# First attention of a two-layer gated attention and mixture-of-experts program: where the expert weights are split, how the softmax is evaluated, and when the values are computed

**Trace summary.** How to read it: one execution, slowest core, us unless ns; L and a number is a source line. 1 busy time by engine, 2 the same in 40 slices (tenths; PEclk the granted TensorE clock), 3 DMA queues, 4 the chain that set the end, 5 groups by cost and what they waited for, 6 DMA issues and landing times. The chain is left out here.

```text
span 1563.8 us, 30547 instructions
## 1 busy us (share of the span) xinstructions
PE 1317.8 (84%) x9756; PEld 983.7 (63%) x9757; DVE 975.7 (62%) x2085; ACT 654.9 (42%) x1979; POOL 652.6 (42%) x651
## 2 busy tenths in 40 slices
PE   6787409899999969799999970079999999999995
PEld 2566408799999945588888860035556655666554
DVE  1887605655555546588888869855666566655650
ACT  1876303433233325588888842023333333323220
POOL 1367744666666651154454433031422243223313
PEclk8655559999999976899999995589999999999998
DMA  4544213643333341001011021032333333232212
GB/s 130 202 143 144 80 25 72 128 62 63 65 64 61 63 101 35 1 22 34 27 34 34 28 68 54 0 136 85 84 75 87 89 77 84 67 108 31 38 14 27
DMA packets 75077, 107.14 MB, mean 69 GB/s; under 512 B 20278, under 2 KB 66876, under 8 KB 71932
## 3 DMA queue, kind: packets, MB, share of 16 engines
q0 software_dynamic: 29312, 37.31, 14.9%
q1 hardware_dynamic: 44700, 68.62, 13.4%
q10 hardware_dynamic: 992, 0.27, 0.1%
HBM read 69.65 MB, written 36.52 MB: 68 GB/s over the span
## 5 line engine op out<-in xcount | busy, mean ns | idle before, releaser
L1699 POOL DMA_INDIRECT out_x<-yo,gidx x64 | 101.5, 1586 | 338.8 <-ACT yo L1779 324.2
L1810 DVE SCALAR_TENSOR_TENSOR hid<-psU,sil 128x512 f32<-128x512 f32 x128 | 88.5, 691 | 188.5 <-ACT sil L1768 186.1
L906 POOL DMA_INDIRECT x_rows<-yo,tabs x78 | 125.1, 1604 | 109.0 <-ACT yo L973 91.4
L1768 ACT ACTIVATE sil<-psG 128x512 f32<-128x512 f32 x128 | 76.4, 597 | 205.3 <-PE psU L115 197.4
L1351 ACT ACTIVATE pr<-psS,mx 128x77 f32<-128x77 f32 x512 | 158.3, 343 | 6.2 <-DVE mx L1482 4.4
L113 PE MATMUL psYb<-W1h,hh 128*128 128x256 f16 x512 | 139.6, 273 | 1.8 <-ACT yo L1779 1.8
L115 PE MATMUL psYb<-W1h,hl 128*128 128x256 f16 x512 | 139.6, 273 | 0.0
L114 PE MATMUL psYb<-W1l,hh 128*128 128x256 f16 x512 | 139.6, 273 | 0.0
L1001 DVE SCALAR_TENSOR_TENSOR hid<-psU,sil 128x512 f32<-128x512 f32 x78 | 53.8, 690 | 128.2 <-ACT sil L964 128.2
L1351 ACT ACTIVATION_READ_ACCUMULATOR pr<-psS,mx 128x1 f32 x512 | 115.1, 225 | 0.0
L113 PE MATMUL psG<-gxh,W1h 128*128 128x512 f16 x256 | 97.9, 382 | 6.4 <-DVE gxl L1801 5.4
(11 more groups left out here) (316 smaller groups left out, 4143.9 us busy)
## 6 DMA issues: line engine op xcount, KB each, us to landing
w1s<-in_w SPq DMA_DIRECT2D x16, 1536.0 KB, 6.4
stage<-in_w SPq DMA_DIRECT2D x8, 1536.0 KB
X<-in_x SPq DMA_DIRECT2D x8, 512.0 KB, 8.9
n_rows<-xc SPq DMA_DIRECT2D x8, 512.0 KB
x_rows<-X SPq DMA_DIRECT2D x8, 512.0 KB
X<-x_rows SPq DMA_DIRECT2D x8, 512.0 KB
out_x<-X SPq DMA_DIRECT2D x32, 128.0 KB, 1.7
n_rows<-xn SPq DMA_DIRECT2D x32, 128.0 KB, 1.8
```

The costliest lines, as they stand in the source:

```text
L906: pool.indirect_dma_start(x1_rows[:, :], bass.IndirectOffsetOnAxis(tabs[:, j, n, 0:1], 0), yo[:, par, n, :], None, compute_op=ALU.add).the ...
L1699: pool.indirect_dma_start(out_rows[:, :], bass.IndirectOffsetOnAxis(gidx[:, half, col:col + 1], 0), yo1[:, j % 2, n, :], None, compute_op= ...
L1768: act.activation(sil1[:, f % 2, :], psG1[f % 2][:], ACT.Silu, scale=1.0 / (SX * SW)).then_inc(d_sil, 1)
L1810: dve.scalar_tensor_tensor(hid1[:, f % 2, :], psU1[f % 2][:], SH / (SX * SW), sil1[:, f % 2, :], ALU.mult, ALU.mult).then_inc(d_hid, 1)
```

**Starting point.**

- median of three runs: 1564.45 us (1563.13 to 1567.84)
- profiled execution: 1565.53 us, span 1563.8 us
- TensorE busy: 1317.8 us (84%)
- VectorE busy: 975.7 us (62%)
- ScalarE busy: 654.9 us (42%)
- GpSimd busy: 652.6 us (42%)

**Computes.**

```python
x = x + tanh(g_xattn[0]) * attention(layernorm(x), ctx, ctx, Wq, bq, Wk, bk, Wv, bv)   # x: (4, 1024, 256), ctx: (4, 77, 192), one head of 256
x = x + tanh(g_ffn[0]) * experts_top2(layernorm(x), gate_w, w1, w2, w3)                # 8 experts, 256 -> 512 -> 256
x = x + tanh(g_xattn[1]) * attention16(layernorm(x), ctx, ...)
x = x + tanh(g_ffn[1]) * experts_choice(layernorm(x), ...)

def attention(query, key, value, Wq, bq, Wk, bk, Wv, bv):
    q, k, v = query @ Wq + bq, key @ Wk + bk, value @ Wv + bv
    return softmax(q @ k.T) @ v
```

**Patch.** It has four parts.

- The weights: ScalarE scaled `stage` in place in one pass and wrote `Wh` in a second; then VectorE and GpSimd each subtracted one half for `Wl`. Now ScalarE writes `Wh` in one pass that includes the scale, and VectorE makes both halves of `Wl` from the unscaled `stage`. GpSimd does none of it. The next load waits for both of VectorE's halves.
- The softmax: VectorE subtracted the row maximum from the scores, ScalarE took one exponential over the group, and VectorE summed it. Now VectorE makes a small negated and scaled maximum, and ScalarE takes one exponential for each of the four tiles, straight from PSUM, with that as its bias and the row sums from its accumulator.
- The setup: the values were fp32 matmuls ahead of the first scores. Now context and value weights are split into fp16 halves, held in the second half of `stage`, and the values are fp16 matmuls behind the first scores. The first group's statistics and normalisation are issued ahead of the rest of the setup.
- The orders and lags of the steps are new on all four engines. Two scratch tiles now lie in others.

```diff
+def after_first(fn):
+
+    def run(g, par):
+        if g > 0:
+            fn(g, par)
+    return run
...
+        halves0 = stage[:, 1, 2 * NKEY:].bitcast(F16)
+        ctxs = [halves0[:, n * 2 * NKEY:(n + 1) * 2 * NKEY].rearrange("p (k n) -> p k n", k=2) for n in range(2)]
+        wvs = [halves0[:, 4 * NKEY + n * 2 * D:4 * NKEY + (n + 1) * 2 * D].rearrange("p (k n) -> p k n", k=2) for n in range(2)]
...
-        PE0_ORDER = [("transposes_in", 1), ("logits", 4), ("transpose_probs", 2), ("transposes_out", 3),
-                     ("attend", 2), ("ranks", 4), ("scores", 1)]
-        ACT0_ORDER = [("normalise_out", 3), ("values_high", 1), ("gap_exp", 4), ("probs_high", 2),
-                      ("normalise_in", 0), ("weights_scale", 2), ("high_out", 3), ("weights_high", 2), ("exps", 1),
-                      ("high_in", 0)]
-        DVE0_ORDER = [("largest", 2), ("subtract", 2), ("weight_second", 5), ("add_base", 5), ("own_ranks", 5),
-                      ("own_rows", 5), ("shift_out", 3), ("values_low", 2), ("stats_in", 0), ("low_in", 1),
-                      ("place", 5), ("top_logits", 4), ("gap", 4), ("top_experts", 4), ("share_sum", 4),
-                      ("top_floats", 4), ("shift_in", 0), ("one_hot", 4), ("probs_low", 2), ("sums", 2),
-                      ("reciprocals", 2), ("chosen", 4), ("factors", 2), ("share", 4), ("weights_low", 3),
-                      ("residual", 2), ("stats_out", 2), ("weight_first", 4)]
-        POOL0_ORDER = [("rstd_out", 3), ("weights_low", 3), ("rstd_in", 0), ("scatter", 5)]
+        PE0_ORDER = [("ranks", 5), ("transpose_probs", 2), ("logits", 4), ("scores", 1), ("transposes_out", 3),
+                     ("attend", 2), ("transposes_in", 0)]
+        ACT0_ORDER = [("normalise_out", 3), ("gap_exp", 4), ("normalise_in", 0), ("high_out", 3), ("exps", 1),
+                      ("values_high", 1), ("weights_high", 2), ("high_in", 0), ("probs_high", 1)]
+        DVE0_ORDER = [("stats_in", 0), ("chosen", 5), ("residual", 3), ("reciprocals", 2), ("stats_out", 3),
+                      ("add_base", 5), ("low_in", 1), ("values_low", 2), ("own_ranks", 5), ("weight_second", 5),
+                      ("own_rows", 5), ("place", 5), ("shift_out", 3), ("weights_low1", 4), ("top_logits", 4),
+                      ("shift_in", 0), ("gap", 4), ("probs_low", 2), ("share_sum", 4), ("top_experts", 4),
+                      ("factors", 2), ("largest", 1), ("share", 4), ("maxima", 1), ("top_floats", 4),
+                      ("weight_first", 4), ("weights_low0", 3), ("one_hot", 4)]
+        POOL0_ORDER = [("rstd_out", 3), ("rstd_in", 0), ("scatter", 5)]
...
-                    wait(sp, s_wl, g - 1)
-                    wait(sp, s_wp, g - 1)
+                    wait(sp, s_wl, 2 * (g - 1))
                     sp.dma_start(stage[:, par, :], a["w0"][g]).then_inc(s_ws[par], 16)
...
-                def weights_low(g, par):
-                    pool.wait_ge(s_wh, g + 1)
-                    pool.tensor_tensor(Wl[:, bass.ds(g * W0E + HW, HW)], stage[:, par, HW:], Wh[:, bass.ds(g * W0E + HW, HW)],
-                                       ALU.subtract).then_inc(s_wp, 1)
...
+                act.wait_ge(s_w2, W2_ALL)
+                for m in range(KD):
+                    act.wait_ge(s_setpe, m + 1)
+                    act.activation(KT[:, m, :], psT[:, m, 0:NKEY], ACT.Identity, bias=bks[:, m:m + 1]).then_inc(s_setact, 1)
+                normalise(0)(0, 0)
+                for k, rows in enumerate((P, DC - P)):
+                    act.activation(ctxs[0][0:rows, k, :], ctxT[0:rows, k, :], ACT.Copy, scale=SC)
+                    act.activation(wvs[0][0:rows, k, :], wv[0:rows, k, :], ACT.Copy, scale=SW)
+                act.activation(bvh[:], bvs[:], ACT.Copy, scale=SW).then_inc(s_cv, 1)
+                for m in range(KD):
+                    act.wait_ge(s_setpe, 3 + m)
+                    act.activation(Mh[:, m, :], (psS, psP)[m][:, 0:NKEY], ACT.Copy, scale=SM).then_inc(s_setact, 1)
+                act.wait_ge(s_setpe, 5)
+                act.activation(c0h[:], psL[0:1, 0:NKEY], ACT.Copy, scale=SX * SM).then_inc(s_setact, 1)
+                act.activation(th[:], th[:], ACT.Tanh).then_inc(s_setact, 1)
...
-                def weights_scale(g, par):
+                def weights_high(g, par):
                     act.wait_ge(s_ws[par], 16 * (g // 2) + 16)
-                    act.activation(stage[:, par, :], stage[:, par, :], ACT.Copy, scale=SW).then_inc(s_we, 1)
-
-                def weights_high(g, par):
-                    act.wait_ge(s_we, g + 1)
-                    act.activation(Wh[:, bass.ds(g * W0E, W0E)], stage[:, par, :], ACT.Copy).then_inc(s_wh, 1)
+                    act.activation(Wh[:, bass.ds(g * W0E, W0E)], stage[:, par, :], ACT.Copy, scale=SW).then_inc(s_wh, 1)
 
                 def exps(g, par):
                     act.wait_ge(s_sub, g + 1)
-                    act.activation(pr[:, par, :, :], pr[:, par, :, :], ACT.Exp, scale=1.0 / (SX * SM)).then_inc(s_exp, 1)
+                    wait(act, s_pt, g - 1)
+                    for i in range(GT):
+                        last = act.activation(pr[:, par, i, :], psS[:, i * LK:(i + 1) * LK], ACT.Exp, bias=nmax[:, par, i:i + 1],
+                                              scale=1.0 / (SX * SM), accum_out=ssum[:, par, i:i + 1])
+                    last.then_inc(s_exp, 1)
...
-                        if n == 0 and g == 0:
-                            values()
                     return run
 
                 def values():
                     for b in range(B):
                         o = psO[0:LK, b, :]
-                        pe.matmul(o, ctxT[:, 0, b * LK:(b + 1) * LK], wv[:, 0, :], start=True, stop=False)
-                        pe.matmul(o, ctxT[0:DC - P, 1, b * LK:(b + 1) * LK], wv[0:DC - P, 1, :], start=False, stop=False)
-                        pe.matmul(o, ones1[0:1, 0:LK], bvs[:], start=False, stop=True).then_inc(s_setpe, 1)
+                        keys = slice(b * LK, (b + 1) * LK)
+                        for k, rows in enumerate((P, DC - P)):
+                            mm3(pe, o, ctxs[0][0:rows, k, keys], ctxs[1][0:rows, k, keys], wvs[0][0:rows, k, :], wvs[1][0:rows, k, :],
+                                k == 0, False)
+                        pe.matmul(o, onesv[0:1, 0:LK], bvh[:], start=False, stop=False)
+                        pe.matmul(o, onesv[0:1, 0:LK], bvl[:], start=False, stop=True).then_inc(s_setpe, 1)
 
                 def scores(g, par):
                     if g == 0:
                         pe.wait_ge(s_setdve, KD + 1)
                     pe.wait_ge(s_xl, KD * g + KD)
-                    wait(pe, s_sub, g)
+                    wait(pe, s_exp, g)
...
+                    if g == 0:
+                        pe.wait_ge(s_cvl, 1)
+                        values()
...
+                dve.wait_ge(s_pc, 9)
+                stats(0)(0, 0)
+                shift_of(0)(0, 0)
+                dve.wait_ge(s_cv, 1)
+                for k, rows in enumerate((P, DC - P)):
+                    dve.scalar_tensor_tensor(ctxs[1][0:rows, k, :], ctxT[0:rows, k, :], SC, ctxs[0][0:rows, k, :],
+                                             ALU.mult, ALU.subtract)
+                    dve.scalar_tensor_tensor(wvs[1][0:rows, k, :], wv[0:rows, k, :], SW, wvs[0][0:rows, k, :],
+                                             ALU.mult, ALU.subtract)
+                dve.scalar_tensor_tensor(bvl[:], bvs[:], SW, bvh[:], ALU.mult, ALU.subtract).then_inc(s_cvl, 1)
+                for m in range(KD):
+                    dve.wait_ge(s_setact, 3 + m)
+                    dve.scalar_tensor_tensor(Ml[:, m, :], (psS, psP)[m][:, 0:NKEY], SM, Mh[:, m, :],
+                                             ALU.mult, ALU.subtract).then_inc(s_setdve, 1)
+                dve.wait_ge(s_setact, 5)
+                dve.scalar_tensor_tensor(c0l[:], psL[0:1, 0:NKEY], SX * SM, c0h[:], ALU.mult, ALU.subtract).then_inc(s_setdve, 1)
...
-                def subtract(g, par):
+                def maxima(g, par):
                     dve.wait_ge(s_smax, g + 1)
-                    wait(dve, s_pt, g - 1)
-                    dve.tensor_tensor(pr[:, par, :, :], scores4, smax[:].unsqueeze(2).to_broadcast([P, GT, LK]),
-                                      ALU.subtract).then_inc(s_sub, 1)
-
-
-                def sums(g, par):
+                    wait(dve, s_exp, g - 1)
+                    dve.tensor_scalar(nmax[:, par, :], smax[:], -1.0 / (SX * SM), None, ALU.mult).then_inc(s_sub, 1)
+
+                def reciprocals(g, par):
                     dve.wait_ge(s_exp, g + 1)
-                    dve.tensor_reduce(ssum[:], pr[:, par, :, :], AX.X, ALU.add).then_inc(s_cf, 1)
-
-                def reciprocals(g, par):
-                    dve.wait_ge(s_cf, 3 * g + 1)
-                    dve.reciprocal(ssum[:], ssum[:]).then_inc(s_cf, 1)
+                    dve.reciprocal(ssum[:, par, :], ssum[:, par, :]).then_inc(s_cf, 1)
...
```

(73 more changed lines are left out.)

**Estimate beforehand.** GpSimd was taken to carry most of the first attention's pipeline loop. Gains of 16 (turns with scatters), 3 (turns before) and 5 us (start) sum to 24 us, giving 1540 us, range 1529 to 1554.

**Effect.** The kernel now needs 1.6% less time.

| | before | after |
|---|---|---|
| median of the runs | 1563.79 us (1562.91 to 1567.84, 4 runs) | 1539.90 us (1537.60 to 1541.36, 4 runs) |
| profiled execution, time and span | 1565.53, 1563.8 us | 1538.73, 1537.0 us |

The ratio is 0.9838, 95% interval 0.9823 to 0.9852: 1.6% faster. The medians differ by 23.9 us, the interval against 1563.79 us is 23 to 28 us, and the profiled spans differ by 26.8 us.

The account below looks back on a forecast made before the run.

Parts of the forecast that it names:

- both effects: First attention, each turn with scatters: the change removes 3.10 us from GpSimd and about 2.9 us from VectorE's shift.
- turns of about 16 us: First attention, once scatters run: turns of about 16 us instead of 19.3, GpSimd keeping 11.5 us and VectorE about 14.
- Turns with scatters: First attention, pipeline turns once table scatters run: some six shortened turns give 16 to 19 us.
- The start: Kernel start: scores come over 12 us earlier, values still take some 7 us before the next steps; 5 us net.
- Turns before the scatters: First attention, pipeline turns before any scatter runs: they gain about 1 us each, 3 us in the sum.
- The sum: Whole gain, all in the first attention, later stages untouched: 16 + 3 + 5 = 24 us.
- The way it could have failed: Shortened turns: next 1.5 MB load may reach ScalarE late; 3 us wait in each would eat the gain, leaving 1564 us.

**Why the prediction was right in direction and size, and which of its steps were off.**

**The main cause.** The kernel became faster (1563.79 to 1539.90 us) mainly because GpSimd's half of the weight split went away. Moving that half to VectorE in the kernel before, with nothing else changed, took off 14.2 us (10 to 19 by its interval) of the 23.9; putting the old split back into the changed kernel, with ScalarE's second pass, cost about 14 us (1553.63 us).

The pipeline goes by turns, one per group of rows. In each, GpSimd makes two deviations (reciprocal standard deviations of a layer norm) and issues the scatters. GpSimd's piece of the split (a 128x1536 subtraction) took 3.10 us in that queue, and it held VectorE's shift of four numbers for 3.05 us instead of 0.15. In the steady turn before, GpSimd's second deviation waited another 1.7 us behind its piece for VectorE's statistics, which stood behind the held shift: with the half moved, the stretch between GpSimd's two deviations fell from 6.16 to 3.26 us, what the shift lost, and the turn from 19.3 to 16.8 us. The piece and the held shift ran at the same time (103.03 to 106.13 and 103.10 to 106.15), so they are one gain and not two; how much of it a short shift alone would give, no run tells. The prediction named both effects and put turns of about 16 us; the five full ones of the changed kernel are 13.6 to 16.4 us, 15.1 on average, where they were 16.5 to 19.4, 18.4 on average.

The Trainium skill, "SBUF — State Buffer", section "Who interferes with whom", says that a VectorE instruction with two SBUF inputs contends with a GpSimd instruction that reads SBUF. The section "Summary: rules for kernel authors" of the same page says that the second of the two to issue is blocked until the first finishes. By that rule the shift ends when GpSimd's piece does, and it would be short again without the piece. The traces agree: the shift that began at 103.10 beside GpSimd's piece of 103.03 to 106.13 ended at 106.15, and without the piece it took 0.16 us.

**Turns with scatters.** The prediction gave them 16 to 19 us, and this step holds. From the start of the first of these turns to the end of the last scatter the traces have 129.0 us before and 111.1 after, 18.0 less; the moved half alone gives 14.7 of it. Two remarks belong to it. Six turns of 3.3 us would be 19.8 us, more than the range that the prediction gave for them; the 16 in its sum is what five give. And it left out a price: with both halves on VectorE, the 64 scatters take 74.4 us instead of 69.3, as more of them meet the weight split. Counted from the first scatter instead of from the start of its turn, the gain is 13.4 us, since 4.5 us of it lie in the first of these turns ahead of its scatters (8.4 us there before, 3.9 after).

**The start.** The prediction took 5 us net, since values of some 7 us would still stand in front of the next steps. The new start alone, in the kernel before, gave 3.6 us; put back to the old one in the changed kernel it cost 8 us by the medians and 3 us in the one traced execution, where TensorE had a higher clock for the fp32 values than in the trace of before. So a term of 5 us lies between what the two runs give, and no run fixes it closer. Its reason was right: with the new start alone the first maximum came 15.4 us earlier, but ScalarE normalised the second group only 4.1 us earlier, because in its order that stands behind the values. These took 8.7 us after the change (25.17 to 33.83, at a granted clock of 0.50). A reading of the two traces alone would have led wrong here: the first scatter is 15.4 us earlier after the change, close to the 15.9 us lead of the first scores, and most of it has another origin; the new start alone brings the first scatter forward by 3.3 us.

**Turns before the scatters.** This is the step that was mis-sized: the prediction gave about 1 us each, 3 us in all. The first turn with scatters starts 10.9 us earlier (82.26 to 71.38). The new start alone gives 3.6 us of that, which leaves 7.3 us for a term of 3. By the traces the moved half gives only 0.7 us of it: the other 2.1 us of its lead were there at the first maximum of scores, with a higher clock. With all changes of the work in the old orders the turn starts 7.5 us earlier, so the new softmax and ScalarE's saved pass give 3.2 us together, and the new orders and lags the last 3.4 us. The prediction had no term for the orders, and did not say what its 1 us a turn was made of. Putting the old split back with ScalarE's second pass of 2.75 us cost 6.7 us there; these numbers point to that pass more than to the held shift, but no run took the pass away alone. They are differences of single traces and take the parts to add up.

**The sum.** The terms were 16, 3 and 5 us, 24 in all; the traces give 18.0, 7.3 and 3.6, 28.9 in all, at the last scatter. The later stages handed back about 2 us, and the two traced executions lie 3 us farther apart in span (26.8) than the medians do (23.9). That 24 fits 23.9 so closely is therefore in part luck; direction, main cause and the size of the turns with scatters are not.

**The orders.** All changes of the work in the old orders took 1543.09 us; the new orders add about 3 us by the ratios, 5 us by the traces, and the intervals do not separate 3 us from nothing.

**The way it could have failed.** The prediction feared that the next weight load reaches ScalarE late. It does: after the change ScalarE waits up to 5.5 us for it, 24.4 us in all. Yet with six of the eight loads left out the kernel took 1537.99 us, within the interval of the changed kernel, and the last scatter ended 0.4 us earlier. GpSimd then waited 6.0 us less for its scatters' indices, and its own instructions, held longer by VectorE's weight split, took most of that back. The 3 us a turn of the prediction's worst case did not come: the five full turns are 3.4 us shorter each, not as long as before.

**What to carry to other kernels.**

Look for a short VectorE instruction whose duration is that of a GpSimd instruction beside it; price a piece of GpSimd work by what it holds up on the other engines as well as by its own time, and where the two run side by side count them once. When a first result comes early, follow the lead to the next thing that each engine does in its fixed order before counting it; here 15 us of lead were worth 4. A wait in the profile need not be worth its length: here 24.4 us of waits for loads went away and 0.4 us at the last scatter came of it; leaving the transfer out tells that in one run. Before a single trace is used for a few microseconds, see whether its execution is near the median of its kernel and whether the clock was the same in the stretch compared.

**What the runs showed of the hardware that was not expected.**

A scatter that GpSimd issues while VectorE makes its part of the low weight half `Wl` from two SBUF inputs is held as well. In the kernel before:

```profile
111.98 1.73 DVE L674 TENSOR_TENSOR Wl<-stage,Wh 128x1536 f16<-128x1536 f32 x1
...
112.51 2.04 POOL L400 DMA_INDIRECT tab<-tokw,slots  x1 [0.30 <-issue]
```

`Wl` ends at 113.71 and the scatter 0.84 us later. In the changed kernel, where a turn has two such pieces on VectorE:

```profile
89.66 1.75 DVE L696 SCALAR_TENSOR_TENSOR Wl<-stage,Wh 128x1536 f16<-128x1536 f32 x1
90.52 1.87 POOL L408 DMA_INDIRECT tab<-tokw,slots  x1 [0.18 <-issue]
92.69 0.97 POOL L408 DMA_INDIRECT tab<-tokw,slots  x1 [0.30 <-issue]
```

`Wl` ends at 91.41 and the scatter at 92.39, 0.98 us later, which is the time of an undisturbed scatter. The one issued at 106.93 behind the `Wl` of 106.10 ends 0.98 us after it too. GpSimd's power for the deviation of four numbers, 1.04 us as a rule, took 2.47 us once in the changed kernel (at 59.63), and with only two weight loads 2.46 us in three turns; the one at 89.14 ended at 91.60, 0.89 us after the `Wl` of 88.96 to 90.71.

In the kernel before, the block went both ways: GpSimd's piece held VectorE's shift for 3 us, and VectorE's piece held a scatter for about 1 us. Moving the work away from GpSimd ended the first and gave the second more chances. No run took these blocks away, so what they cost in kernel time stays open; the scatters' sum of 74.4 us against 69.3 bounds their growth through the change at 5.1 us of GpSimd time.

TensorE's granted clock in the same early stretch was not the same in each execution. From 26 to 34 us, with the same fp32 values to make, it was 0.50 in the trace of before, 0.71 and 0.72 (by halves of the stretch) with GpSimd's half moved, and 0.88 and 0.97 in the changed kernel with the old start; the values took 12.6 us in the first and 7.4 us in the last. Why it differed, no run shows.
